# Rotary attention: queries and keys projected channel-major for pairs of items, scores in four array quarters

## What was changed

Wq's and Wk's columns are reordered on the way in, so that a chunk of 128 channels holds the even halves (or the odd halves) of four heads. The weights become the stationary operand and the positions of two items (256 columns) the moving one, so queries and keys come out channel-major. In even steps the queries of a pair are projected, in odd steps its keys; values are projected for one item in every step. The rotation then pairs two halves of a bank, is written to qT or kT, and is summed in place. A head's score is the sum of two products over 32 rows, with four heads in four quarters of the array and four score banks. The root of the head size moves into the exponential's scale, and the mask uses one number, 2^66. Values share two projection banks with queries and keys (three banks before), and one transpose bank serves probabilities and output (two before).

```diff
-        bank_p = sh.bank[1:4]
-        bank_s = sh.bank[4:6]
-        bank_t = sh.bank[6:8]
+        bank_p = sh.bank[1:3]
+        bank_s = sh.bank[3:7]
+        bank_t = sh.bank[7]
...
+                    turned = (qT, kT)[odd][r // 2 % 2][:, n, :]
+                    bank = bank_p[(0, 1, 1, 0)[n]]
...
+                    dve.tensor_tensor(turned.rearrange("p (ai t) -> p ai t", t=P),
+                                      bank[:, :].rearrange("p (ai t) -> p ai t", t=P),
+                                      cos[:, None, :].to_broadcast([P, 4, P]), ALU.mult).then_inc(r1_ready, 1)
+                    dve.tensor_tensor(r2[n % 2][:, :].rearrange("p (a i t) -> p a i t", a=2, i=2),
+                                      bank[:, :].rearrange("p (a i t) -> p a i t", a=2, i=2)[:, ::-1, :, :],
...
                 denominators()
-                row_max(0)
-                row_max(1)
-                copy_x()
-                subtract(0)
-                subtract(1)
+                residual_and_next()
                 rope(0)
                 high_context()
-                tables()
+                row_max(0)
+                subtract(0)
                 rope(1)
+                row_max(1)
                 row_max(2)
-                residual()
                 row_max(3)
+                subtract(1)
+                rope(2)
                 subtract(2)
+                low_x()
                 subtract(3)
-                low_x()
-                rope(2)
                 low_out(0)
+                rope(3)
                 low_out(1)
-                rope(3)
...
+                def project(n):
...
+                    if n in (2, 5):
+                        n = n // 3
+                        pe.wait_ge(c_low, t + 1)
+                        wait_from(pe, r2_ready, 4 * t + (1, 3)[n])
...
+                    n = (0, 1, None, 2, 3)[n]
...
+                    if n == 0:
+                        wait_from(pe, r2_ready, 4 * t)
+                    elif n == 1:
+                        wait_from(pe, v_ready, 2 * t)
+                    elif n == 2:
+                        pe.wait_ge(r2_ready, 4 * t + 2)
+                    else:
+                        pe.wait_ge(v_ready, 2 * t + 1)
+                    w, src = (wq, wk)[odd], (xT, cTs)[odd][pp]
+                    bank = bank_p[(0, 1, 1, 0)[n]]
+                    for a in range(2):
+                        c = n * 2 * P + a * P
+                        for k in range(KD):
+                            mm = split_products(pe, bank[:, a * 2 * P:(a + 1) * 2 * P], [x[:, k, c:c + P] for x in w],
+                                                [x[:, k, :, :].rearrange("c i t -> c (i t)") for x in src],
+                                                start=(k == 0), stop=(k == KD - 1))
+                    mm.then_inc(qk_done, 1)
...
+                    wait_from(pe, sub_ready, 4 * b)
+                    q, k = qT[(r - S_SC) // 2 % 2], kT[(r - S_SC) // 2 % 2]
+                    groups = [slice(HALF * j, HALF * (j + 1)) for j in range(G)]
+                    for j, g in enumerate(groups):
+                        pe.matmul(bank_s[j][:, :], ones[g, :], maskrow[p][g, None, :].to_broadcast([HALF, C, P]),
+                                  start=True, stop=False)
+                    for c in range(C):
+                        for a in range(2):
+                            at = slice((2 * a + i) * P, (2 * a + i + 1) * P)
+                            for j, g in enumerate(groups):
+                                mm = pe.matmul(bank_s[j][:, c * P:(c + 1) * P], q[g, c, at], k[g, c, at],
+                                               start=False, stop=(c == C - 1 and a == 1))
+                    mm.then_inc(scores_done, 1)
...
-                project_qk(0)
-                turn_bank("qk", 0)
-                scores(0)
-                project_qk(1)
-                turn_bank("qk", 1)
-                turn_bank("qk", 2)
-                project_v(0)
-                turn_bank("qk", 3)
-                turn_bank("p", 0)
-                scores(1)
-                turn_bank("p", 1)
-                project_qk(2)
+                project(0)
+                scores()
+                turn_probs(0)
+                project(1)
+                turn_probs(1)
                 turn_x()
-                turn_bank("p", 2)
-                turn_bank("p", 3)
-                project_v(1)
-                turn_bank("o", 0)
-                turn_bank("o", 1)
-                project_qk(3)
+                project(2)
+                turn_probs(2)
+                project(3)
+                turn_probs(3)
+                project(4)
+                apply(0)
+                project(5)
+                apply(1)
                 project_output(0)
                 project_output(1)
```

More of the change, by code:

```diff
@@ L856, in rotary_attention @@
         HB = BANK // HW
-        mask_u8 = sb("mask_u8", [P, B], U8)
+        G = P // (HW // 2)
+        C = H // G
+        HALF = HW // 2
+        PARTS = ("high", "low")
+        neg = sb("neg", [P, 2])
         mask_bytes = [sb(f"mask_bytes{i}", [P, P], U8) for i in range(4)]
-        mcol = sb("mcol", [P, B])
-        neg = sb("neg", [P, 2])
         maskrow = [sb(f"maskrow{i}", [P, P], BF16) for i in range(2)]
         ones = sb("ones", [P, P], BF16)
[L863 to L868, removed]
+        xc = sb("xc", [P, D])
+        xT = [[sb(f"xT{i}_{n}", [P, KD, 2, P], F32R) for n in PARTS] for i in range(2)]
+        cTs = [[sb(f"cTs{i}_{n}", [P, KD, 2, P], F32R) for n in PARTS] for i in range(2)]
         cT = [sb(f"cT{i}", [P, KD, P]) for i in range(2)]
-        tabk = [sb(f"tabk{i}", [P, 2, HW]) for i in range(2)]
-        r1 = [sb(f"r1_{i}", [P, BANK]) for i in range(2)]
         r2 = [sb(f"r2_{i}", [P, BANK]) for i in range(2)]
-        roped = [sb(f"roped{i}", [P, 2, E]) for i in range(2)]
-        qT = [sb(f"qT{i}", [P, KE, P]) for i in range(2)]
-        kT = [sb(f"kT{i}", [P, KE, P]) for i in range(2)]
+        qT = [sb(f"qT{i}", [P, C, BANK]) for i in range(2)]
+        kT = [sb(f"kT{i}", [P, C, BANK]) for i in range(2)]
         v = [sb(f"v{i}", [P, E]) for i in range(4)]
@@ L918, in rotary_attention @@
         y_ready = sem("y_ready")
+        pT_done = sem("pT_done")
+        pT_ready = sem("pT_ready")
+        o_done = sem("o_done")
         o_high = sem("o_high")
@@ L930, in x_of, with slot @@
             return xs[:, bass.ds(b * D, D)]
[L933 to L963, removed]
+        def slot(h):
+            return C * (h % G) + h // G
+        S_SC, S_AV, S_Z, S_LN = 2, 3, 4, 5
         def pair_count(b, r, parity):
@@ L1051, in rope @@
                 def rope(n):
-                    b, p = t, r % 2
-                    if not live(b):
+                    if not live(t):
                         return
[L1056 to L1069, removed]
+                    odd = r % 2
@@ new lines, in rope @@
+                    turned = (qT, kT)[odd][r // 2 % 2][:, n, :]
+                    bank = bank_p[(0, 1, 1, 0)[n]]
+                    cos, sin = (cst[:, CONST[x]:CONST[x] + w] for x, w in (("cos", P), ("sin", 2 * P)))
+                    dve.wait_ge(qk_done, 4 * t + n + 1)
+                    wait_from(dve, rope_ready, 4 * t + n - 1)
+                    if n == 0:
+                        wait_from(dve, scores_done, t - 2 - odd)
+                    dve.tensor_tensor(turned.rearrange("p (ai t) -> p ai t", t=P),
+                                      bank[:, :].rearrange("p (ai t) -> p ai t", t=P),
+                                      cos[:, None, :].to_broadcast([P, 4, P]), ALU.mult).then_inc(r1_ready, 1)
@@ L1082, in subtract @@
                         dve.wait_ge(max_ready, 4 * b + g + 1)
[L1083 to L1087, removed]
+                        if g == 0:
+                            wait_from(dve, pT_done, 4 * (b - 1))
+                        dve.tensor_tensor(e[p][:, C * g:C * g + C, :],
+                                          bank_s[g][:, :].rearrange("q (h k) -> q h k", h=C),
+                                          mx[p][:, C * g:C * g + C, None].to_broadcast([P, C, P]),
                                           ALU.subtract).then_inc(sub_ready, 1)
@@ L1117, in residual @@
                             dve.wait_ge(stored[p], pair_count(b - 2, r - S_LN - 2, p))
-                        dve.tensor_scalar(fin[p][:, :], z[p][:, :], mv[p][:, 0:1], rstd[p][:, 1:2],
+                        dve.tensor_scalar(fin[p][:, :], x_of(b), mv[p][:, 0:1], rstd[p][:, 1:2],
                                           ALU.subtract, ALU.mult).then_inc(xn_ready, 1)
+                    b, p = t - S_Z, (r - S_Z) % 2
+                    if live(b):
+                        dve.bn_stats(stats[:, :], x_of(b)).then_inc(stats_ready, 1)
+                        dve.wait_ge(stats_ready, 2 * b + 1)
+                    b = t + 2
+                    if live(b):
+                        wait_from(dve, xT_done, b)
```

(211 more changed lines are left out.)

108 lines of the change are left out of this document (38 added, 70 removed).

## The program it belongs to

```python
def rope(x):
    ...
    x1, x2 = (x[..., 0::2], x[..., 1::2])
    r1 = x1 * cos - x2 * sin
    r2 = x2 * cos + x1 * sin
    out = jnp.stack([r1, r2], axis=-1).reshape(B, S, H, D)
...
q = rope((decoder_query @ Wq).reshape(B, Sq, H, Dh))
k = rope((encoder_key_value @ Wk).reshape(B, Skv, H, Dh))
v = (encoder_key_value @ Wv).reshape(B, Skv, H, Dh)
q = q.transpose(0, 2, 1, 3) * (1.0 / jnp.sqrt(jnp.asarray(Dh, q.dtype)))
scores = jnp.einsum('bhqd,bhkd->bhqk', q, k)
scores = jnp.where(m, scores, jnp.asarray(-1000000000.0, scores.dtype))
attn = jax.nn.softmax(scores, axis=-1)
out = jnp.einsum('bhqk,bhkd->bqhd', attn, v).reshape(B, Sq, H * Dh) @ Wo
x = decoder_query + out
y = (x - mu) * jax.lax.rsqrt(var + 0.001) * ln_gamma + ln_beta
```

## Baseline

| | before |
|---|---|
| time, median of 3 | 1603.04 us |
| time of the profiled execution | 1596.0 us |
| its span | 1594.2 us |
| TensorE matmul busy in the span | 1506.7 us (95%) |
| VectorE busy | 1210.9 us (76%) |
| ScalarE busy | 982.6 us (62%) |
| GpSimd busy | 1019.4 us (64%) |

### One profiled run, no edit

One profiled execution on the slowest core, in us unless ns is written; L12 is line 12 of the kernel. 1 busy time (PEld: TensorE's weight loads), 2 busy tenths in 40 slices (PEclk: granted clock), 3 DMA queues, 4 the chain that ended last, 5 costly groups with the idle time before them and its releaser, 6 DMA issues. The chain is left out here.

```text
span 1594.2 us, 38327 instructions
## 1 busy us (share of the span) xinstructions
PE 1506.7 (95%) x13056; PEld 1289.5 (81%) x13056; DVE 1210.9 (76%) x2130; ACT 982.6 (62%) x1865; POOL 1019.4 (64%) x1108
## 2 busy tenths in 40 slices
PE   5999999879999997999999969999999999999996
PEld 4777777657777775999999958888888888888885
DVE  6999999579999995544444357788888888888884
ACT  4999999669999996444344324444444444444452
POOL 4988898559988884544444425566666666666664
PEclk9999999889999997999999979999999999999998
DMA  9000000000000000000000000000000000000000
GB/s 342 24 1 0 0 0 0 7 15 18 14 16 15 15 10 1 1 1 0 0 0 1 1 16 12 9 16 15 15 14 14 14 14 14 14 14 15 15 8 17
DMA packets 28877, 28.65 MB, mean 18 GB/s; under 512 B 6912, under 2 KB 27520, under 8 KB 28544
## 3 DMA queue, kind: packets, MB, share of 16 engines
q1 hardware_dynamic: 28800, 27.63, 5.5%
HBM read 23.42 MB, written 4.19 MB: 17 GB/s over the span
## 5 line engine op out<-in xcount | busy, mean ns | idle before, releaser
L1156 POOL TENSOR_TENSOR rot_roped<-rot_r 128x512 f32<-128x512 f32 x128 | 167.6, 1309 | 211.5 <-DVE rot_r L1066 211.4
L304 POOL TENSOR_TENSOR a_y<-a_e,a_rows 128x1024 f32<-128x1024 f32 x128 | 240.2, 1898 | 9.1 <-PE bank L514 4.6
L289 POOL TENSOR_TENSOR a_half<-a_e 128x512 f32<-128x512 f32 x128 | 163.3, 1293 | 19.7 <-ACT a_e L396 19.7
L226 DVE TENSOR_REDUCE a_mx<-bank 128x4 f32<-128x512 f32 x256 | 163.2, 676 | 16.3 <-PE bank L503 15.8
L514 PE MATMUL bank<-cst,a_y 128*128 128x128 f32 x1024 | 169.0, 290 | 0.5 <-POOL a_y L304 0.5
L236 DVE TENSOR_TENSOR a_e<-bank,a_mx 128x512 f32<-128x512 f32 x256 | 165.6, 668 | 0.0
L388 ACT ACTIVATE a_pT<-bank 128x512 uint8<-128x512 f32 x256 | 147.0, 605 | 16.1 <-PE bank L514 13.4
L514 PEld LDWEIGHTS bank<-cst,a_y 128*128 128x128 f32 x1024 | 116.3, 144 | 48.0 <-issue 40.8
L1173 POOL TENSOR_TENSOR rot_e<-rot_e,rot_rows 128x512 f32<-128x512 f32 x128 | 130.5, 1042 | 35.7 <-DVE rot_rows L1039 35.7
L74 PE MATMUL bank<-ff_h_high,ff_w_high 128*128 128x256 f32 x512 | 146.6, 286 | 6.4 <-DVE ff_h_low L670 6.4
L755 ACT ACTIVATE ff_gl<-bank,col 128x256 f32<-128x256 f32 x128 | 60.6, 474 | 144.9 <-PE bank L74 144.9
(11 more groups left out here) (149 smaller groups left out, 4634.8 us busy)
## 6 DMA issues: line engine op xcount, KB each, us to landing
a_cT<-in_ctxT SPq DMA_DIRECT2D x32, 128.0 KB, 2.0
rot_cT<-in_ctxT SPq DMA_DIRECT2D x32, 128.0 KB, 2.1
out<-rot_fin SPq DMA_DIRECT2D x32, 128.0 KB, 1.7
xs<-in_x SPq DMA_DIRECT2D x1, 3200.0 KB, 17.2
ff_w<-in_ff_w SPq DMA_DIRECT2D x1, 2048.0 KB, 11.7
ff_w<-in_ff_w SPq DMA_DIRECT2D x1, 1024.0 KB, 14.1
Wq<-in_Wq SPq DMA_DIRECT2D x1, 1024.0 KB, 15.4
Wk<-in_Wk SPq DMA_DIRECT2D x1, 1024.0 KB, 11.6
```

What stands on the lines that cost most here:

```text
L226: dve.tensor_reduce(mx[p][:, 4 * g:4 * g + 4], bank_s[g % 2][:, :].rearrange("q (h k) -> q h k", h=4), AX.X, ALU.max).then_inc(max_ready, 1)
L289: pool.tensor_tensor(half[:, hs, :], e[p][:, hs, 0:P // 2], e[p][:, hs, P // 2:P], ALU.add).then_inc(half_ready, 1)
L304: pool.tensor_tensor(y[p][:, hs, :], e[p][:, hs, :], rows[p][:, 2, hs, None].to_broadcast([P, 8, P]), ALU.mult).then_inc(y_ready, 1)
L1156: pool.tensor_tensor(roped[p][:, n % 2, half * BANK:(half + 1) * BANK], r1[n % 2][:, :], r2[n % 2][:, :], ALU.add).then_inc(rope_ready, 1)
```

## Measured

The kernel now needs 2.8% less time.

The changed kernel takes 1556.36 us (median of four runs, 1555.44 to 1558.63) against 1602.69 us before (1600.7 to 1603.56): a ratio of 0.9715, 95% interval 0.9698 to 0.9732, 46 us less. The profiled executions span 1594.2 and 1554.9 us, 39.3 us apart; the profiled one of before, at 1596.0 us, was quicker than the four timed ones.

What follows compares the result with a forecast made beforehand. The prediction took TensorE's order of work in the rotary stage as the bound. Per step, 19.64 - 1.6 - 0.2 + 0.5 + 0.1 = 18.4 us; over 32 steps 38 us less, 1565 us, 8 times in 10 between 1540 and 1596.

Steps and rivals of the forecast that it cites:

- That TensorE's order sets the step: Rotary stage: TensorE is busy all 68 us of the stretch, VectorE 55.61, so the change must shorten TensorE's order of work.
- The transposes: TensorE's rotary step: sixteen transposes of rotated queries and keys are removed, 1.6 us less a step.
- The mask products: TensorE's rotary step: two pairs become one group of four quarters, 0.2 us less a step if four run at once.
- The scores: TensorE's rotary step: 64 records instead of 32 take 1.98 to 3.97 us by overlap; +0.5 us a step taken.
- The projections: TensorE's rotary step: the same columns in twice as many matmuls, no change expected.
- The waits: Rotary step: TensorE waits for VectorE's rotations and, between output groups, for copy and subtraction; 0.1 us a step allowed.
- The step: Rotary stage, one key projection to the next: 19.64 us becomes 18.4 us, 1.2 us less, over 32 steps.
- The strongest way to slower: Scores' quarters overlap no further than halves (+1.98 us) and waits cost 0.3 us a step: near 1618 us; slower 0.11.

## Looking back

### Why the prediction was right, and where it was off

The main cause: in the rotary stage TensorE is never idle, and the change takes sixteen transposes, 1.75 us, out of its 19.65 us step, while the scores in four quarters cost no more than in two halves (1.88 against 1.97 us). The step became 18.04 us and the kernel 46 us faster, 1556.36 against 1602.69 us. Shown by: putting sixteen transposes whose results nothing reads back on TensorE alone made the ordinary step 19.75 us and the kernel 1633.48 us (24 us of that lie in a few longer steps, told below), with ScalarE and VectorE left at the changed kernel's work, and letting only two quarters work at once made the step 19.48 us and the kernel 1604.72 us. Taking about 1 us of VectorE's 16 us out of a step left it at 18.03 us.

- **That TensorE's order sets the step** held, before and after. The prediction took it from TensorE's 68 busy us in a stretch of 68; the runs confirm it from both sides: added transposes lengthened the ordinary step by 1.71 us, and 1 us less work on VectorE left it as it was.
- **The transposes**, sized at 1.6 us a step from a group of eight, were 1.75: the two groups of four beside the eight took 0.53 and 0.43 us, more for each transpose than the 0.79 us of the eight.
- **The mask products**, sized at 0.2 us less, gave 0.23.
- **The scores** are the term that was mis-sized. The prediction set 0.5 us more, a guess between full overlap of four quarters (1.98 us) and none beyond halves (3.97). They came to 0.09 us less. At the full clock records start 29 ns apart with four quarters at work, 52 with two and 95 with one, so four quarters give 3.2 of the 4 times that they could. The Trainium skill, "TensorE: Matmul & The Clock Gate", in "Why this matters for your kernels", says that a matmul over 32 rows takes as long as one over 128 and that the gain lies in tiles working at once, 3.07 times for four tiles of 512 columns. The trace agrees in kind with the gain, 3.2 times here for float32 records of 128 columns; no run here shows how long such matmuls over 128 rows take.
- **The projections**, said to cost no change, cost 0.27 us more: twice as many matmuls of 256 columns for queries and keys, 6.08 against 5.86 us, and 0.05 for values.
- **The waits**, set at 0.1 us, are not a term that can be read alone. What else changed on TensorE adds up to 0.19 us more: 0.45 more in the products with values and the output projection, 0.26 less in the other transposes. Of the output projection's 0.30, its first two matmuls start 0.22 us apart instead of 0.12, its two halves 0.06 us further apart than neighbouring matmuls, where the second half needs the copy and the subtraction that the prediction named, and the others follow each other at 0.119 us instead of 0.113. No run here settles how much of it is waiting.
- **The end of the kernel** was left out of the sum, and gave back 7.3 us in the trace: with one transpose bank and no projection in between, the four groups of an item's transposes wait for ScalarE's copy of the group before, 5.4 us for an item, and the second half of its products with values waits for the first half's copy and subtraction, for each of the last three items. No run gave the second bank back, so what share of the 7.3 us these waits are is not shown.
- **The step** was put at 18.4 us and is 18.04; 32 steps at 1.2 us less gave 1565 us, 9 above the measured time. The scores' term was 0.6 us too much in each step, 19 us over 32 steps and so more than that whole miss; the projections and the kernel's end took part of it back. That the errors of the terms had opposite signs is luck.
- **The strongest way to slower**, quarters that overlap no further than halves, was put at 1618 us with waits. With only two quarters at work at once, and nothing else altered, the changed kernel took 1604.72 us in one run, 6 us above the kernel before in runs beside it (1598.54): a record over 32 rows in pairs takes 52 ns, not the 62 ns that a record over 64 rows took.

### What to carry to other kernels

Where one engine's order fills the step to the last slot, what is taken out of that order is worth its start-to-start time (1.75 us for sixteen transposes here), and what other engines save counts for nothing beside it: 1 us less work on VectorE left the step as it was. A product split in halves over fewer rows cost nothing more on TensorE here, with its pieces issued in turn to different quarters of the array; issued quarter after quarter, the same pieces took 6.55 instead of 1.88 us, a little of it through a lower clock, so the loop order matters as much as the split. The loss of a buffer that a long step hides, such as the second transpose bank here, still shows where the pipeline drains.

### What the runs showed of the hardware that was not expected

TensorE's loop here is close to a length at which it no longer runs without stops. Its round of four steps holds 4 x 202 matmuls and as many weight loads. With 32 or 128 instructions more in a round, TensorE stopped once or twice a round for 0.87 to 2.55 us, with nothing that it waited for, and the instruction queue moved 89 and 95 packets instead of 53; with the change's number of instructions there is no such stop, even when letting two quarters work at once made the step 1.45 us longer. In the middle of the stage, from 1160 to 1360 us, the changed kernel's instruction queue moved no packet, and 22 in each of the kernels with added instructions. The Trainium skill, "Runtime: NRT & Kernel Launch", in "Instruction fetch mechanics", says that instructions come in blocks of 256 and that a taken branch to a block not at hand forces a fetch before work goes on. The traces agree in kind: the stops of 2.33 to 2.55 us lie where the loop begins again. That the stops are TensorE's fetches is inferred from these numbers; no run shows for which engine a packet came. A microsecond that an edit adds to a large loop is thus not always its own.

With one quarter of the array at work at a time, TensorE's granted clock fell to a mean of 0.81 to 0.93 over a step, part of it at the lower of the two levels (1.2 instead of 2.4 GHz), although the trace shows TensorE busy for the whole stretch; with four quarters at work it stayed at 1.00. The 215 us more than the change that this kernel took hold both the lost overlap, some 134 us, and the lost clock.
